# Marks of swaps made by TensorE in the first sort of a session-score kernel, with the copies of values one stage later

### What is the reference?

```python
# item_emb 37501 x 128, 450000 edges (dst, src, value), 1024 sessions of 50 items
def conv(emb, rows, cols, vals):
    h = acc = emb
    for _ in range(2):
        h = segment_sum(vals[:, None] * h[cols], rows, num_segments=37501)
        acc = acc + h
    return acc / 3
g = conv(item_emb, dst, src, adj_values)
seq = take_along_axis(g[items], alias[:, :, None], axis=1)
sess = seq.sum(axis=1)
q = sess @ Wq.T + bq; k = seq @ Wk.T + bk; v = seq @ Wv.T + bv
w = softmax(einsum('bd,bld->bl', q, k) / sqrt(128))
select = 12 * normalize(einsum('bl,bld->bd', w, v))
scores = select @ normalize(g).T                      # 1024 x 37501
```

### Which lines change?

In the first set, stages from the 13th on (except those just before and just after a turn, and the last) get their marks from TensorE. It multiplies the lower places of the old keys with the identity and the lower places of the new keys with minus the identity, into the same PSUM region, so that what is left is not zero where the pair was swapped. There are two matmuls of 512 columns for each. DVE leaves out the compare. The copies of values under the marks of such a stage are issued on DVE after the minimum and the maximum of the next stage. The marks lie in one of two pairs of PSUM banks in turn. The smallest bin of a key moves from 1 to 12, for both sets, and the places of bins are taken from keys accordingly.

```diff
+def one_direction(k, j):
+
+    return k <= COLUMN_BITS or j < COLUMN_BITS or k == PHASES
+
+
+def marked_by_pe(k, j):
+
+    after_turn = k > COLUMN_BITS and (j == k - 1 or (k < PHASES and j == COLUMN_BITS - 1))
+    return stage_of(k, j) >= FIRST_MARKED and not (before_turn(k, j) or after_turn or (k, j) == (PHASES, BLOCK_BITS))
+
+
+def stages_to(k, j):
+
+    return [(y, b) for y in range(1, k + 1) for b in range(y - 1, j - 1 if y == k else -1, -1)]
+
+
+def marks_to(k, j):
+
+    return sum(marked_by_pe(y, b) for y, b in stages_to(k, j))
...
+def stage_before(k, j):
+
+    return (k, j + 1) if j < k - 1 else (k - 1, 0)
...
+            def mark(k, j):
+
+                s, x, bit = stage_of(k, j), turns_before(k, j), column_bit(j)
+                kin, kout = (keys[0][(s + x + n) % 2].rearrange("p (b two h) -> p b two h", two=2, h=2 ** bit)[:, :, 0, :]
+                             for n in range(2))
+                marks = pair(s % 2)
+                last = stage_before(k, j)
+                pe.wait_ge(swapped[0], halves_done(0, *stage_before(*last)))
+                pe.wait_ge(compared[0], halves_done(0, *last))
+
+                def half(lowers, n):
+                    if bit == COLUMN_BITS - 1:
+                        return lowers[:, 0, n * 512:n * 512 + 512]
+                    blocks = SORT_COLS // 4 >> bit
+                    return lowers[:, n * blocks:(n + 1) * blocks, :]
+
+                for n in range(2):
+                    pe.matmul(marks[:, n * 512:n * 512 + 512], ident[:, :], half(kin, n), start=True, stop=False,
+                              skip_group_check=True)
+                if one_direction(k, j):
+                    pe.wait_ge(lowers_made, lowers_to(k, j))
+                else:
+                    pe.wait_ge(compared[0], halves_done(0, k, j))
+                for n in range(2):
+                    made = pe.matmul(marks[:, n * 512:n * 512 + 512], minus[:, :], half(kout, n), start=False, stop=True,
+                                     skip_group_check=True)
+                made.then_inc(marks_made, 1)
+
+            for k, j in stages_to(PHASES, BLOCK_BITS):
+                if marked_by_pe(k, j):
+                    mark(k, j)
+                if before_turn(k, j):
+                    x, first_j = (2 * (k - COLUMN_BITS), COLUMN_BITS - 1) if j == 0 else (2 * (k - COLUMN_BITS) - 1, k - 1)
+                    turn_keys(0, x, k, j, k, first_j)
+                    turn_vals(0, x, k, j)
...
+            done(dve.tensor_scalar(minus[:, :], row_f[:, 0:P], part_f[:, 0:1], -1.0, ALU.is_equal, ALU.mult))
...
-            def sort_stage(z, k, j, from_turn):
+            HELD = "held"
+
+            def sort_stage(z, k, j, from_turn, swaps_before):
 
                 s, x = stage_of(k, j), turns_before(k, j)
                 bit, y = column_bit(j), k - COLUMN_BITS
                 kin, kout, vout = keys[z][(s + x) % 2], keys[z][(s + x + 1) % 2], vals[z][(s + 1) % 2]
                 vin = turned_ps if from_turn and z == 0 else vals[z][s % 2]
                 mirrored = k <= COLUMN_BITS and j == k - 1
-                one_way = k <= COLUMN_BITS or j < COLUMN_BITS or k == PHASES
+                one_way = one_direction(k, j)
+                by_pe = z == 0 and marked_by_pe(k, j)
                 whole = bit == 0 or (bit == 1 and one_way and not mirrored)
                 if from_turn and z:
                     for _ in range(IDLE_SLOTS):
                         yield
                 if s:
-                    last = (k, j + 1) if j < k - 1 else (k - 1, 0)
+                    last = stage_before(k, j)
                     dve.wait_ge(compared[z], halves_done(z, *last))
                     if z:
                         dve.wait_ge(swapped[z], halves_done(z, *last))
                     elif s > 1:
-                        dve.wait_ge(swapped[z], halves_done(z, *((last[0], last[1] + 1) if last[1] < last[0] - 1
-                                                                 else (last[0] - 1, 0))))
+                        dve.wait_ge(swapped[z], halves_done(z, *stage_before(*last)))
+                        wait_past(dve, marks_made, marks_to(*last))
                 if from_turn:
                     dve.wait_ge(keys_placed[z], x * TURN_BANKS)
                 parts = 2 if z == 0 and before_turn(k, j) else 1
                 width = SORT_COLS // parts
-                all_marks = marks_ps if z and not before_turn(k, j) else swap[z][s % len(swap[z])]
+                all_marks = (pair(s % 2).bitcast(I32) if by_pe else
+                             marks_ps if z and not before_turn(k, j) else swap[z][s % len(swap[z])])
                 if z:
                     dve.wait_ge(uppers_copied, s + 1)
                 cols = [slice(p * width, (p + 1) * width) for p in range(parts)]
@@ -1165,19 +1239,32 @@
                     elif z:
                         uppers = uppers_ps.rearrange("p (b way c h) -> p b way c h", way=2, c=2 ** (y - bit - 1), h=2 ** bit)
                         pairs = [(a, uppers[:, :, w], *more) for w, (a, b, *more) in enumerate(pairs)]
-                    for w, (a, b, c, d, above) in enumerate(pairs):
-                        dve.tensor_tensor(above, a, b, ALU.is_lt if w else ALU.is_gt).then_inc(sort_step[z], 1)
-                    yield
-                    for w, (a, b, c, d, above) in enumerate(pairs):
-                        dve.tensor_tensor(d if w else c, a, b, ALU.min).then_inc(sort_step[z], 1)
+                    if by_pe:
+                        for w, (a, b, c, d, above) in enumerate(pairs):
+                            lower = dve.tensor_tensor(d if w else c, a, b, ALU.min)
+                        if one_way:
+                            lower.then_inc(lowers_made, 1)
+                    else:
+                        for w, (a, b, c, d, above) in enumerate(pairs):
+                            dve.tensor_tensor(above, a, b, ALU.is_lt if w else ALU.is_gt).then_inc(sort_step[z], 1)
+                        yield
+                        for w, (a, b, c, d, above) in enumerate(pairs):
+                            dve.tensor_tensor(d if w else c, a, b, ALU.min).then_inc(sort_step[z], 1)
+                        compares[z] += 2 * len(pairs)
                     yield
                     for w, (a, b, c, d, above) in enumerate(pairs):
                         highest = dve.tensor_tensor(c if w else d, a, b, ALU.max)
                     highest.then_inc(compared[z], 1)
-                    compares[z] += 2 * len(pairs)
                     yield
+                yield from swaps_before
+                steps_done = compares[z]
+                if by_pe:
+                    yield HELD
                 dve.wait_ge(vals_copied[z], s + 1)
-                dve.wait_ge(sort_step[z], compares[z])
+                if by_pe:
+                    dve.wait_ge(marks_made, marks_to(k, j))
+                else:
+                    dve.wait_ge(sort_step[z], steps_done)
...
+                held_swaps = ()
                 for k in range(1, PHASES + 1):
                     for j in range(k - 1, -1 if k < PHASES else BLOCK_BITS - 1, -1):
                         to_tiles = k > COLUMN_BITS and j == k - 1
                         to_runs = COLUMN_BITS < k < PHASES and j == COLUMN_BITS - 1
-                        yield from sort_stage(z, k, j, to_tiles or to_runs)
+                        swaps = sort_stage(z, k, j, to_tiles or to_runs, held_swaps)
+                        held_swaps = ()
+                        for step in swaps:
+                            if step == HELD:
+                                held_swaps = swaps
+                                break
+                            yield
```

More of the change, by code:

```diff
@@ L48 @@
 BIN_SHIFT = 24
-LAST_KEY = float(2 ** 23)
+FIRST_BIN = 12
+LAST_KEY = (LOW_BINS + FIRST_BIN) << BIN_SHIFT
+FIRST_MARKED = 12
 PIECES = ((129, BINS), (111, 129), (92, 111), (LOW_BINS + 1, 92), (0, 18), (18, 37), (37, 56), (56, LOW_BINS + 1))
@@ L139, in halves_done, with lowers_to @@
     return stage_of(k, j) + 1 + turns
+def one_direction(k, j):
[7 more added lines that the diff above has]
+    return sum(marked_by_pe(y, b) for y, b in stages_to(k, j))
+def lowers_to(k, j):
+    return sum(marked_by_pe(y, b) and one_direction(y, b) for y, b in stages_to(k, j))
+def stage_before(k, j):
+    return (k, j + 1) if j < k - 1 else (k - 1, 0)
 def group_of(k, j, slot):
@@ L297, in bass_graph_session_scores @@
         ident = sb("ident", [P, P], F32)
+        minus = sb("minus", [P, P], F32)
         ones_f = sb("ones_f", [P, P], F32)
@@ L369, in bass_graph_session_scores @@
         keys_placed = [sem(f"keys_placed{z}") for z in range(SETS)]
+        lowers_made = sem("lowers_made")
+        marks_made = sem("marks_made")
         uppers_copied = sem("uppers_copied")
@@ L436, in end_of @@
             low, high = PIECES[k]
-            bits = (low + 128 - LOW_BINS + 1) * 2 ** BIN_SHIFT - 1 if low >= LOW_BINS else (high + 1) * 2 ** BIN_SHIFT
```

(16 more changed lines are left out.)

### What does the profiler show before the change?

The page is one execution under the profiler, slowest core; times in us unless marked ns, Lnnn a source line. Parts: engine busy times, 40 slices in busy tenths (PEclk is TensorE's granted clock), DMA queues, the critical chain, the costliest instruction groups (busy, mean ns, idle before and its releaser), DMA issues.

```text
span 11571.8 us, 127488 instructions
## 1 busy us (share of the span) xinstructions
PE 6398.9 (55%) x33706; PEld 5636.8 (49%) x33706; DVE 7844.8 (68%) x18035; ACT 1291.1 (11%) x1188; POOL 7677.8 (66%) x8024
## 2 busy tenths in 40 slices
PE   3011555556555555555555555555555555555588
PEld 3011555555555555555545555555555555555344
DVE  9999999898997555555555555555555555555754
ACT  2433222222220000000000000000000000000434
POOL 0001777777777777777777777777777777777553
PEclk9855777777777777777777777777777777777799
DMA  0000222222222222222222222222222222322376
GB/s 20 0 0 20 54 54 54 53 54 53 53 54 63 62 62 62 61 61 62 62 62 58 58 58 58 59 58 58 58 58 59 58 58 58 95 71 54 121 261 253
DMA packets 801874, 763.19 MB, mean 66 GB/s; under 512 B 520979, under 2 KB 634260, under 8 KB 801430
## 3 DMA queue, kind: packets, MB, share of 16 engines
q0 software_dynamic: 256512, 525.85, 18.0%
q1 hardware_dynamic: 468050, 190.76, 5.8%
q10 hardware_dynamic: 77124, 44.34, 1.3%
HBM read 562.34 MB, written 198.00 MB: 66 GB/s over the span
## 4 chain that ended last, share of the span: by engine, by line
POOL 42%; issue 21%; PE 15%; DMA 11%; DVE 10%; ACT 0%; POOLq 0%; DVEq 0%; ACTq 0%; SPq 0%
POOL room L559 40%; PE banks L660 12%; DMA room<-h_table,edges 6%; DMA room<-in_emb,edges 5%; POOL room L582 2%; DVE table L1172 2%; DVE table L1169 2%; DVE table L1203 1%; DVE table L1206 1%; PE banks L739 1%; DVE table L1191 1%; DVE room L1469 1%; DVE room L1471 1%; PE banks L602 0%; DVE table L1315 0%
## 5 line engine op out<-in xcount | busy, mean ns | idle before, releaser
L660 PE MATMUL banks<-room 128*128 128x128 f32 x30464 | 5514.8, 355 | 4137.4 <-DMA room<-h_table,edges 2040.2
L660 PEld LDWEIGHTS banks<-room 128*128 128x128 f32 x30464 | 5085.2, 261 | 4566.7 <-DMA room<-in_emb,edges 1990.3
L1315 DVE TENSOR_TENSOR table<-table,banks 128x256 f32 x7616 | 3131.5, 411 | 3318.5 <-PE banks L660 3285.9
L559 POOL DMA_INDIRECT room<-in_emb,edges x3808 | 3659.3, 961 | 2264.4 <-DMA tile_place<-tile_places 1104.5
L559 POOL DMA_INDIRECT room<-h_table,edges x3808 | 3620.5, 951 | 1177.3 <-issue 1037.7
L1290 DVE TENSOR_SCALAR room<-row_f,edges 128x256 f32<-128x256 f32 x7616 | 3157.5, 415 | 13.2 <-DMA h_table<-table 9.9
L582 POOL DMA_INDIRECT room<-g_table,room x400 | 396.8, 992 | 333.2 <-PE banks L721 195.3
L932 ACT ACTIVATE room<-table 128x896 f32 (+1 forms) x42 | 39.8, 949 | 4804.9 <-DVE table L1315 4796.4
L739 PE MATMUL banks<-table,room 128*128 (+1 forms) x1184 | 540.4, 611 | 23.6 <-ACT room L969 22.6
L623 PE MATMUL banks<-ident,table 128*128 128x128 f32 x208 | 48.8, 424 | 779.4 <-DVE table L1175 771.5
L623 PEld LDWEIGHTS banks<-ident,table 128*128 128x128 f32 x208 | 40.9, 223 | 785.6 <-issue 454.2
(11 more groups left out here) (190 smaller groups left out, 2662.6 us busy)
## 6 DMA issues: line engine op xcount, KB each, us to landing
out_scores<-room SPq DMA_DIRECT2D x288, 512.0 KB, 3.1
room<-in_emb,edges POOLq DMA_INDIRECT x3808
room<-h_table,edges POOLq DMA_INDIRECT x3808
room<-in_emb SPq DMA_DIRECT2D x98, 192.0 KB, 2.6
edges<-sorted_edges SPq DMA_DIRECT2D x952, 12.0 KB
tile_place<-tile_places SPq DMA_DIRECT2D x952, 0.0 KB
h_table<-table ACTq DMA_DIRECT2D x4, 2432.0 KB, 10.5
g_table<-table ACTq DMA_DIRECT2D x4, 2432.0 KB, 11.6
```

Source lines behind the costliest of these rows:

```text
L559: pool.indirect_dma_start(rows[:, q % 4 * QUARTER + t, :], None, source, bass.IndirectOffsetOnAxis(edges[q // 2][:, at:at + 1], 0),).then_ ...
L660: last = pe.matmul(product_ps(q, t)[:, h * DIM:(h + 1) * DIM], places[:, (q % 2) * QUARTER + t, h * P:(h + 1) * P], rows[:, q % 4 * QUARTE ...
L1315: dve.tensor_tensor(into, into, product_ps(q, t), ALU.add).then_inc(folds[y] if t < QUARTER - 1 else folded[y][q % 4], 1)
```

### How long did it take before?

| | us |
|---|---|
| median of 3 runs | 11567.76 |
| lowest, highest | 11565.37, 11589.62 |
| profiled execution, its span | 11573.55, 11571.8 |
| DVE busy | 7844.8 (68%) |
| POOL busy | 7677.8 (66%) |
| PE busy | 6398.9 (55%) |
| ACT busy | 1291.1 (11%) |
| L660 matmuls, x30464 | 5514.8 |
| L739 matmuls, x1184 | 540.4 |
| first transfers of tile places for the gathers, on the chain | from 1098.21 |

### Faster or slower?

The kernel now needs 0.67% less time.

The kernel took 11,491.1 us (median of four runs, 11,481.5 to 11,511.3) against 11,569.4 us before (median of four, one more than in the table above); the ratio is 0.9933, with an interval of 0.9918 to 0.9948. The gain lies wholly in the first sort. DVE's last clearing of the table marks the end of that sort.

What follows compares the result with a forecast made beforehand. The first sort, paced by DVE, was taken to bound the kernel until about 1,090 us, its savings shortening the end one for one. 141 - 28 - 10 = 103 us saved gave 11,465 us, range 11,430 to 11,520.

Steps and rivals of the forecast that it cites:

- the main term: First sort: the compare leaves DVE in 126 of 164 stages, 1.12 us each, saving 141 us.
- DVE then needs 4.6 us per stage: First sort, stages without the compare: DVE needs 4.6 us, where a stage with two copies started every 5.75 us.
- The turns: At 11 of 13 turns held copies precede ScalarE's value copy and key placing: 2.5 us lost each, 28 us in all.
- ScalarE's copy as beginning 0.13 us after the swap: First sort: ScalarE's 1.90 us value copy begins 0.13 us after the swap and fits behind minimum and maximum, 2.3 us.
- TensorE behind the turns: First marked stage after each turn: no held copies hide TensorE's second pair, some 0.7 us each, 10 us in all.
- The strongest way to a slower kernel: First sort: TensorE at half clock, stages 7.1 us, 170 us more, 11,738 us; chance of slower 0.06.

### Why was the prediction nearly right, and which term it lacked?

The forecast was 11,465 us, a gain of 103 us, and 11,491 us was measured, a gain of 78 us, inside the range of 11,430 to 11,520. The direction and the main term were right. One term of 20 us was missing, and two others had the wrong size, in opposite directions; that the total stayed inside the range is in part luck.

**The main cause.** In the first sort DVE sets the pace, and the change takes one pass of 1.137 us over 1,024 columns off DVE in 126 of 164 stages: 143 us. (A pass is one DVE instruction over all pairs, here the compare.) Nothing else of weight runs beside that sort, so the end of the kernel moves with the end of the sort: the sort ended 77.9 us sooner and the medians lie 78.3 us apart. This step of the forecast held (141 us were forecast). Taking the compare away turns into time only because the copies run one stage later: with the marks on TensorE and the copies left in their own stage, DVE waited 186 us for marks and the kernel was 51.5 us slower than before.

**What failed: "DVE then needs 4.6 us per stage".** The measured stage is 4.83 us. I subtracted the compare from the old stage and took the order of waits as unchanged. But the minimum of a stage waits for the copies of values of two stages back, and with late copies these are the instructions that DVE has issued directly before it. The step from that copy to the minimum then took 1.35 us (median) instead of 1.16: the minimum started some 0.09 us after the copy's end, where the compare used to start 0.10 us ahead of it. With the wait set one stage further back, and as many waits in number, the step fell to 1.15 us in the mean, the stage to the forecast's 4.62 us, and the sort ended 20.9 us sooner; relative to before, the gain rose from 78.3 to 99.9 us. With late copies alone, DVE making all marks and TensorE idle beside it, the step was 1.38 us. So the loss belongs to the wait on the instruction just issued. The Trainium skill, page "VectorE: DVE Perf Modes", section "The DRAIN you can't avoid", has eight copies taking the same time with a semaphore after each as with one at the end, and says that the semaphore costs nothing extra there. If that held for this wait too, the older wait would have changed nothing; here it was worth 0.18 us a step, and the measurement decides.

**The turns: 28 us forecast, some 21 us measured.** The forecast was that at 11 turns the late copies come ahead of the work of the turn and lose 2.5 us each. The mechanism was right. In the stage ahead of a turn DVE must first run the late copies, then wait for ScalarE's copy of the values, then copy for its own stage. The wait was 1.96 us at each of 11 turns, and once more at the last stage, which I had left out. From the keys being done to the next compare it is 6.8 us instead of 3.0, where I expected 7.9. The idle rows of the twelve waits are 23.5 us; from start to start they cost 26.7 us, and 5.9 us of old short waits of DVE at turns are gone, which leaves 20.8 us, 2.1 of them at the last stage. With late copies alone the same waits of 1.96 us appeared. (I had read ScalarE's copy as beginning 0.13 us after the swap. It began 0.13 us after the start of the next compare, and 0.03 us after the swap's end; nothing in the sum hangs on it.)

**TensorE behind the turns: 10 us forecast, 21.5 us measured.** The first marked stage after a turn has no late copies behind which the second pair of matmuls can hide; that was right. There are twelve waits (eleven behind turns, one at the first marked stage), so my 0.7 us each would have given 8 us, not 10. Five of them are 1.04 us. Two are 2.17 us, and the rest are 1.3 to 3.7 us, for two reasons that I did not weigh. In stages of both directions the second pair waits for the maximum and not for the minimum; that lifts four waits from 1.04 to 2.17 us at least. And the clock was not always full there: in one of these four the records of the second pair took 3.50 us, at about the 1.2 GHz level, instead of 1.88. The twelve waits split into 12 x 1.04 = 12.5 us, 4 x 1.13 = 4.5 us for the maximum, and 4.5 us more in the five waits behind records at the lower clock. In 500 to 900 us the granted clock was 0.83 and 0.84 in the mean.

**The clock as a whole held.** The strongest way to a slower kernel was TensorE at half clock with stages of 7.1 us, 11,738 us in all. The granted clock was 1.00 in 170 to 300 us and 0.96 in 300 to 500 us, with TensorE busy 74% and 73% of the time, and plain stages in an unbroken run had no row of idle time before the marks' use. Only the first marked stage and the stretches around turns had records at the lower level. The Trainium skill, page "TensorE: Matmul & The Clock Gate", section "What's actually happening", gives just two levels, 1.2 and 2.4 GHz; the records, 0.43 us from start to start at full clock and 0.85 us in the slow stretch, agree with it.

**The sum.** From start to start it is 143.3 - 19.9 - 20.8 - 22.6 = 80.0 us, of which the sort shows 78, against 141 - 28 - 10 = 103 us forecast. (The waits on TensorE are 21.5 us of idle rows and 22.6 us from start to start.) The missing term is the 20 us of the long step. The turns were forecast 7 us too dear and the waits behind them 12.6 us too cheap. The last 2 us I did not trace.

### What carries over to other kernels?

When work is moved one stage later in an in-order queue, read every wait again and ask how far back the instruction lies that it names. One that was long done may now be the one just issued, and on DVE that took 0.2 us each time. It is cheap to name an older one, if nothing needs the newer; here that alone was worth 21 us.

Ask, when a pass moves to an idle engine, whether its answer is needed at once. Here it was: with the copies left in their own stage DVE waited 186 us for marks where 143 us of compares were saved. The offload and the delay belong together, and each alone was a loss (51.5 and 45.4 us). Places where the delayed chain must be brought to an end (eleven turns, the last stage) paid a wait of 1.96 us each, so long unbroken runs of stages gain most.

### What did the runs show of the hardware?

- A DVE instruction of 1,024 columns starts 1.15 us after the start of its predecessor if it waits for older ones (94 steps with the older wait), and 1.34 us after it if it waits for that predecessor itself (87 steps of the changed kernel).
- Marks read from PSUM made the predicated copies no slower: 1,273 against 1,268 ns.
- A granted clock of 1.00 in an idle stretch says nothing of the clock that the next burst gets. In the changed kernel TensorE had been idle for 12.80 us when its first marks began. Their four records took 3.75 us, and such a four took 1.98 us 16 us later, while the row of the granted clock reads 1.00 for all of 170 to 300 us:

```profile
180.30 3.75 PE L720 MATMUL banks<-table,ident 128*128 128x512 f32 x4 [12.80 <-DVE table L1256]
...
196.15 1.98 PE L720 MATMUL banks<-table,ident 128*128 128x512 f32 x4 [0.93 <-DVE table L1278]
```

- In the same way, with late copies alone and no TensorE instruction between 170 and 300 us the row read 1.00, and 0.55 in the 200 us from 500 us on, with short bursts of transposes.
